# Cross attention: another static order of the steps, over eight slots, with six exponential buffers

## The diff under test

`steps()` writes the list in another order. The loop over pairs of slots is replaced by a string of tokens for one quad: M is `max`, S is `scores`, W is `weigh`, G is `max_rows` and `gather`, J is the next `key` or `value` job, X is an output or query step in those quads that have one, K is `stack_k`, C is `combine`. The number of `max`, `scores`, `weigh`, `key`, `value` and `query` steps stays as it was.

- Before, two slots are S M W W S M and then one side step (G, or a job if there is one). After, a quad is the string `ORDER`.
- Runs of whole-array steps (W, G, J, X) between runs of partial-row steps (M, S): in a quad without X the new string has six, thus twelve changes; the old list has four pairs W W, one G and two jobs in a quad, seven runs apart, thus fourteen changes.
- `weigh` comes up to four slots behind its `scores` (before: two), and the exponentials have six buffers (before: four).
- The maxima run 17 slots ahead (before: 18).
- The keys and values of item 0 come in a block ahead of the first `max` (before: between the first maxima), and the queries of batch elements 1 to 3 come in quads of the batch element before (before: between the first maxima).

```diff
@@ -269,8 +269,12 @@
     NU = 3
     NV = 2
     UNITS = 3
-    NE = 4
-    LEAD = 18
+    NE = 6
+    LEAD, ROWS_AT = 17, 10
+    AHEAD = (13, 14)
+    OUT_AT, QUERY_AT = (2, 3), (5, 9)
+    ORDER = ("M W W G M S M W W S M C K J M S S W W S C M X W W C S S M J M S").split()
+    BEHIND = 4
 
     def __init__(self, c, name, ctx_t, wq, wk, wv, wo, bq, bk, bv, bo, kscratch, load=None):
         super().__init__(c)
@@ -340,13 +344,21 @@
 
     def filling(self):
 
-
         values = lambda i: [("value", i, t) for t in range(self.KT // 2)]
-        queries = lambda b: [("query", b, mt) for mt in range(2)]
-        first = values(0)
-        out = self.keys(0, 1) + first[0:2] + queries(1) + first[2:4] + queries(2) + queries(3)
+        out = []
         for i in range(1, self.ITEMS):
             out += self.keys(i, 0) + self.keys(i, 1) + values(i)
+        return out
+
+    def follow(self, step):
+
+        out = [step]
+        if step[0] == "value" and step[2] % 2 == 1:
+            m = 2 * (step[1] + 1) + step[2] // 2
+            out += [("split", m)] if m < 2 * self.ITEMS else []
+            out += [("ctx", m + 2)] if m + 2 < 2 * self.ITEMS else []
+        if step[0] == "query" and step[2] == 1:
+            out.append(("stack_q", step[1]))
         return out
 
     def steps(self):
@@ -360,50 +372,66 @@
             out += keys[0:1] + [("split", 1), ("norm",)] + keys[1:2]
             out += queries[0:1] + [("stack_k", 0)] + queries[1:] + [("stack_q", 0), ("rest_k",)]
         out += [("ctx", 2), ("ctx", 3), ("late",)]
-        total = self.SLOTS * self.ITEMS
-        batch = self.SLOTS * self.NKB
+        for step in self.keys(0, 1) + [("value", 0, t) for t in range(self.KT // 2)]:
+            out += self.follow(step)
+            if step == ("key", 0, 1, 1):
+                out.append(("stack_k", 1))
+        total, quads = self.SLOTS * self.ITEMS, 4 * self.ITEMS
+        per_batch = 4 * self.NKB
         jobs = self.filling()
-        outputs = [(batch * (b + 1) + at, (kind, b)) for b in range(B)
-                   for at, kind in ((18, "turn_out"), (22, "project_out"))]
-        for t in range(-self.LEAD, total + 24, 2):
-            top = t + self.LEAD
-            quad, at = divmod(t, 8)
-            side = []
-            if at == 0 and 0 <= quad + 1 < 4 * self.ITEMS:
-                side.append(("max_rows", quad + 1))
-            if at == 0 and 0 <= quad - 2 < 4 * self.ITEMS:
-                side.append(("gather", quad - 2))
-            if not side and outputs and outputs[0][0] <= t:
-                side.append(outputs.pop(0)[1])
-            while len(side) < (2 if t < 0 else 1) and jobs and self.may_fill(jobs[0], t):
-                side.append(jobs.pop(0))
-            for odd in range(2):
-                if 0 <= t + odd < total:
-                    out.append(("scores", t + odd))
-                if top < total:
-                    out.append(("max", top + odd))
-                if odd == 0:
-                    out += [("weigh", n) for n in (t - 2, t - 1) if 0 <= n < total]
-            if top < total and top % 8 == 6:
-                out.append(("place_max", top // 8))
-            for step in side:
-                out.append(step)
-                if step[0] == "value" and step[2] % 2 == 1:
-                    m = 2 * (step[1] + 1) + step[2] // 2
-                    out += [("split", m)] if m < 2 * self.ITEMS else []
-                    out += [("ctx", m + 2)] if m + 2 < 2 * self.ITEMS else []
-                if step[0] == "query" and step[2] == 1:
-                    out.append(("stack_q", step[1]))
-            unit, at_u = divmod(t + 32, 16)
-            if at_u == 0 and 2 <= unit < 2 * self.ITEMS:
-                out.append(("stack_k", unit))
-            if t == 2 - self.LEAD:
-                out.append(("stack_k", 1))
-            if quad >= 2 and at >= 2:
-                b, kb = divmod((quad - 2) // 4, self.NKB)
-                if kb == self.NKB - 1 and b < B:
-                    out.append(("combine", b, (quad - 2) % 4, at // 2 - 1))
-        assert not jobs and not outputs
+        extra = {}
+        for b in range(B):
+            for at, kind in zip(self.OUT_AT, ("turn_out", "project_out")):
+                extra[per_batch * (b + 1) + at] = kind, b
+            if b + 1 < B:
+                for mt, at in enumerate(self.QUERY_AT):
+                    extra[per_batch * b + at] = "query", b + 1, mt
+        top = 0
+
+        def maximum():
+            steps = [("max", top)]
+            return steps + [("place_max", top // 8)] if top % 8 == 7 else steps
+
+        while top < self.LEAD:
+            out += maximum()
+            top += 1
+            if top == self.ROWS_AT:
+                out.append(("max_rows", 0))
+            if top in self.AHEAD:
+                out += self.follow(jobs.pop(0))
+        for quad in range(quads + 4):
+            scores, weighs, parts = 8 * quad, 8 * quad - self.BEHIND, 0
+            b, kb = divmod((quad - 2) // 4, self.NKB)
+            summing = quad >= 2 and kb == self.NKB - 1 and b < B
+            for token in self.ORDER:
+                if token == "M" and top < total:
+                    out += maximum()
+                    top += 1
+                elif token == "S":
+                    if scores < total:
+                        out.append(("scores", scores))
+                    scores += 1
+                elif token == "W":
+                    if 0 <= weighs < total:
+                        out.append(("weigh", weighs))
+                    weighs += 1
+                elif token == "G":
+                    if quad + 1 < quads:
+                        out.append(("max_rows", quad + 1))
+                    if 0 <= quad - 2 < quads:
+                        out.append(("gather", quad - 2))
+                elif token == "K" and quad % 2 == 0 and quad // 2 + 2 < 2 * self.ITEMS:
+                    unit = quad // 2 + 2
+                    assert all(k in out for k in self.keys(unit // 2, unit % 2))
+                    out.append(("stack_k", unit))
+                elif token == "J" and jobs and self.may_fill(jobs[0], scores):
+                    out += self.follow(jobs.pop(0))
+                elif token == "X" and quad in extra:
+                    out += self.follow(extra.pop(quad))
+                elif token == "C" and summing:
+                    out.append(("combine", b, (quad - 2) % 4, parts))
+                    parts += 1
+        assert not jobs and not extra and top == total
         return out
 
     def may_fill(self, job, t):
```

## The program it belongs to

```python
x: (4, 256, 256)         # B, S, D; 16 heads of 16
ctx_1024: (4, 4096, 256) # the context
q = heads(layernorm(x) @ Wq + bq)
k, v = heads(ctx @ Wk + bk), heads(ctx @ Wv + bv)
scores = einsum("bhqd,bhkd->bhqk", q, k) / sqrt(16)
x = x + merge(einsum("bhqk,bhkd->bhqd", softmax(scores), v)) @ Wo + bo
```

## Baseline

| | |
|---|---|
| time, median of 3 runs | 4344.85 us |
| the profiled execution's own time | 4319.2 us |
| its span | 4317.4 us |
| granted TensorE clock, mean | 0.972 |
| TensorE (PE) busy | 3977.4 us, 92% |
| VectorE (DVE) busy | 3008.9 us, 70% |
| ScalarE (ACT) busy | 2808.3 us, 65% |
| GpSimd (POOL) busy | 1810.4 us, 42% |
| `max` reductions on VectorE, L759 | 1024, 1247.5 us |
| exponentials on ScalarE, L683 | 1024, 1030.1 us |

### Its profile

How to read it: one execution, slowest core, us unless ns; L and a number is a source line. 1 busy time by engine, 2 the same in 40 slices (tenths; PEclk the granted TensorE clock), 3 DMA queues, 4 the chain that set the end, 5 groups by cost and what they waited for, 6 DMA issues and landing times. The chain is left out here.

```text
span 4317.4 us, 81181 instructions
## 1 busy us (share of the span) xinstructions
PE 3977.4 (92%) x30224; PEld 2838.1 (66%) x30224; DVE 3008.9 (70%) x6897; ACT 2808.3 (65%) x5769; POOL 1810.4 (42%) x1862
## 2 busy tenths in 40 slices
PE   5999999988979999999999999976999999976999
PEld 3555555545757888888878888864555555544877
DVE  4777777776777777667676676644777777767845
ACT  2777777777967776777777777733766777764422
POOL 3333322303557565555555555523322232202654
PEclk7999999999989999999999999997999999997999
DMA  6666656536020101011100011017666665522365
GB/s 166 124 119 112 113 113 114 103 60 219 1 77 5 35 27 35 15 37 35 34 28 21 31 35 35 16 39 160 116 114 109 119 113 114 103 39 63 95 193 187
DMA packets 208193, 353.22 MB, mean 82 GB/s; under 512 B 26927, under 2 KB 110564, under 8 KB 205745
## 3 DMA queue, kind: packets, MB, share of 16 engines
q1 hardware_dynamic: 200217, 337.64, 35.3%
q0 software_dynamic: 7584, 10.39, 0.7%
HBM read 256.70 MB, written 114.98 MB: 86 GB/s over the span
## 5 line engine op out<-in xcount | busy, mean ns | idle before, releaser
L759 DVE TENSOR_REDUCE xa_m_part<-xa_unit 128x2 f32<-128x1024 f32 x1024 | 1247.5, 1224 | 511.2 <-PE xa_unit L907 510.0
L683 ACT ACTIVATE xa_ex<-xa_unit 128x1024 f32<-128x1024 f32 x1024 | 1030.1, 1019 | 258.5 <-PE xa_unit L891 253.2
L921 PE MATMUL xa_pv<-xa_ex,xa_vs 128*17 128x256 f32 x8192 | 546.3, 383 | 7.2 <-ACT xa_ex L683 7.0
L907 PE MATMUL xa_unit<-xa_ks,xa_q_base 48*128 48x512 f32 x2048 | 436.0, 424 | 117.3 <-ACT xa_ex L683 85.9
L1068 POOL TENSOR_SCALAR lt_p<-lt_p,lt_stat 128x192 f32<-128x192 f32 x384 | 354.5, 923 | 446.5 <-DVE lt_stat L1058 446.0
L891 PEld LDWEIGHTS xa_unit<-xa_q_base,xa_ks 50*128 50x128 f32 x4096 | 311.6, 185 | 315.9 <-issue 242.6
L891 PE MATMUL xa_unit<-xa_q_base,xa_ks 50*128 50x256 f32 x4096 | 501.0, 324 | 10.6 <-DVE xa_m_part L759 6.3
L1921 PE MATMUL lt_bank<-lt_wp,lt_xt 128*128 128x512 f32 x1728 | 467.7, 413 | 12.9 <-DVE lt_xt L1749 6.2
L1078 ACT ACTIVATE lt_p<-lt_p,lt_stat 128x128 f32<-128x128 f32 (+1 forms) x768 | 321.7, 420 | 154.4 <-DVE lt_stat L1053 151.8
L1921 PEld LDWEIGHTS lt_bank<-lt_wp,lt_xt 128*128 128x128 f32 x1728 | 316.7, 193 | 78.6 <-DVE lt_xt L1749 9.5
L618 POOL TENSOR_SCALAR xa_m_neg<-xa_m_blk 128x8 f32<-128x8 f32 x128 | 29.7, 232 | 777.0 <-DVE xa_m_blk L770 777.0
(11 more groups left out here) (334 smaller groups left out, 7908.1 us busy)
## 6 DMA issues: line engine op xcount, KB each, us to landing
xa_ks<-keys SPq DMA_DIRECT2D x372, 256.0 KB, 8.6
keys<-xa_kp SPq DMA_DIRECT2D x128, 512.0 KB, 3.3
xa_cx<-in_ctx_t SPq DMA_DIRECT2D x64, 512.0 KB, 6.0
lt_u<-in_lt_wqkv SPq DMA_DIRECT2D x54, 256.0 KB, 3.5
places<-in_moe_blank SPq DMA_DIRECT2D x47, 258.0 KB, 8.7
moe_xs<-places SPq DMA_DIRECT2D x47, 258.0 KB, 3.1
lt_w<-in_lt_w SPq DMA_DIRECT2D x6, 1408.0 KB, 6.0
xa_q_base<-xa_m_rows SPq DMA_DIRECT2D x512, 2.0 KB
```

The source lines that it names most:

```text
L683: act.activation(x.ex[:, n % x.NE, :, :], x.place_of[step][:, :, :].rearrange("p o (j s) -> p (o j) s", j=2), ACT.Exp).then_inc(*x.ex_done ...
L759: dve.tensor_reduce(x.m_part[:, i % 2, qt, 2 * pair:2 * pair + 2, ch:ch + 1], x.place_of[step][:, :, :], AX.X, ALU.max).then_inc(*x.dve_ou ...
L907: mm = pe.matmul(bank[:, odd, :], x.q_base[rows, pair, b * S + qt * P:b * S + (qt + 1) * P], x.ks[unit % x.NU][rows, pair % 4, ch * 512:(c ...
L921: mm = pe.matmul(x.pv[32 * j:32 * j + x.VW, 0:S], x.vs[:, i % x.NV, kt, 4 * g + j, :], x.ex[:, n % x.NE, 2 * (j % 2) + j // 2, :], start=( ...
```

## Expected

The prediction took TensorE to bound the two cross attentions and summed 4345 - 26 (changes) - 51 (waits) - 2 (start) to about 4266 us, with a range of 4210 to 4335 us.

## On the chip

Run time went down by 4.3%.

The kernel after takes 4159.22 us (median of 4 runs, 4147.84 to 4161.52) against 4345.12 us before: a ratio of 0.9569, 95% interval 0.9552 to 0.9585, thus 186 us less.

What follows compares the result with a forecast made beforehand.

Steps and rivals of the forecast that it cites:

- TensorE bounds the two stages: Both cross attentions: between 200 and 900 us TensorE is busy 670.55 of 700 us, VectorE 533.95, ScalarE 494.27.
- Two changes fewer between partial-row and whole-array matmuls: TensorE in each quad: a change costs about 0.1 us, so two fewer save 0.2 us, about 26 us in all.
- The waits: Waiting in each quad: most of TensorE's idle 0.59 us and some hidden waiting go, 0.4 us per quad, 51 us.
- Each unit is free when its next user comes: Three PSUM units under the new string: each free in time, mostly with 0.1 to 0.5 us to spare.
- The start is even: Start of a stage: item 0's keys and values fill a TensorE wait, one slot of lead goes, about 2 us saved.
- The strongest way to the other side, margins too thin: PSUM units in each quad: lateness adds 0.8 us against 0.6 saved, about 4370 us; chance of slower by over 0.3%: 0.08.

## Afterwards

### Why the prediction was right in its direction and wrong in its size

The two cross attentions work in quads of eight slots, 64 quads to a stage. On TensorE each slot has a `max`, a `scores` and a `weigh` step; `max` and `scores` (the unit steps) fill the same three PSUM units, which VectorE's reductions and ScalarE's exponentials drain.

The main cause of the outcome is the order of the steps inside a quad, which took away TensorE's waits for these three units. With nothing but the old pattern of pairs put back into the kernel after, the time rose by 3.6%, about 152 us beside the 186 us that the change gained. The second cause is the start of each stage: with the queries of the later batch elements put back there, the time rose by about 46 us.

- **TensorE bounds the two stages.** Right. It is busy 599.4 of 600 us after, and a quad away from the ends of a batch element fell from 13.9 us on average (14.8, 14.8, 13.9 and 12.2 us in turn) to 12.65 us with the same work in it.
- **Two changes fewer between partial-row and whole-array matmuls save 0.2 us a quad, 26 us in all.** The size is about right (0.13 us a quad, 17 us, by what the other terms leave), but it is the small term. A quad with two jobs in the kernel after with its old pairs put back (13.92 us) and one of after (12.65 us) hold the same 7.67 us of weighings, jobs and transposes, read from start to start; `max` and `scores` take 6.25 us in the old pairs and 4.98 us in the new string. Of the 1.27 us between them, 0.94 us are lost where two pairs stand unparted (four steps take 2.06 us; 1.12 us is my estimate without the wait, from a run of three at 0.89 us and one step more at 0.23 us), 0.20 us in the pair behind the transposes (0.86 against 0.66 us; its `max`, too, starts 1.62 us after the `scores` whose unit it takes), and 0.13 us are left for the two changes. The Trainium skill (TensorEngine Tiling (Array Packing), Key Properties) says that a change of the tiling mode drains TensorE; the `max` that took 0.33 us ahead of a `weigh` and 0.23 us ahead of a `scores` agrees, though no row shows the drain itself. That changes are not what decides was shown by a string with ten of them, which puts six unit steps in a row: it took 1.0159 times as long as the kernel before.
- **The waits give back 0.4 us a quad, 51 us in all.** This is the step that failed most. The mechanism was right, the size was not: the waits were 1.14 us a quad (0.94 and 0.20 us, above), and times 128 quads about 146 us. The prediction took the 0.59 us that the profile prints as TensorE's idle time for nearly all of the waiting, and gave the hidden part no size of its own. But matmul ends are modelled, and a stall prints less idle time than it takes, or none: before, the `max` that started 1.05 us after the step ahead of it, a stall of 0.81 us, showed 0.66 us, and in a run where whole-array work stood behind each pair a `scores` lost 0.31 us and its matmuls showed nothing (the weight load of the next step showed 0.35 us). The Trainium skill (Perfetto Trace Analysis, the note at its opening) says that matmul busy time is a bad metric for how close a kernel is to its roofline, since matmuls are pipelined, and names the busy share of the weight loads as a better one. These traces agree: between 200 and 800 us matmuls were busy 574.9 us before and 599.4 after, 4% more, and weight loads 338.1 and 370.5 us, 10% more, while a quad became 9% shorter. Adding up clean steps by their starts would have shown it: before, four pairs with their weighings at 2.32 us, two jobs at 1.59 us and the transposes at 0.53 us are 13.0 us, and the quad took 14.0 us.
- **Each unit is free when its next user comes.** Right for the new string, but for the last three quads of a stage. In every kernel that was run, a step that takes the unit of a `scores` starts 1.61 us after it or later. The limit seen most, 1.62 us, is 0.54 us to the start of the exponential, 1.02 us of it and 0.06 us back. Before, 113 and 114 steps in the two stages stood at this limit (1.64 us or less), after 6 and 6. In a regular quad of after no step comes sooner than 1.88 us after the one whose unit it takes, since runs are of two or three unit steps (three being the number of units) and 0.98 us or more of whole-array work parts them. Behind a `max`, whose reduction takes 1.22 us, the margin is smaller: the shortest such distance in any run is 1.71 us.
- **The start is even, about 2 us.** Wrong: each stage began its exponentials 24.5 us earlier, 49 us in all. The prediction looked at item 0's keys and values, which fill a wait, and passed over the six `query` steps that left the start. Those go through the same two staging buffers and the same in-order DMA queue as the keys. Between 40 and 100 us GpSimd waited 29.5 us before for staging writes to land, and not at all after. TensorE stood idle 11.78 and 4.84 us there before, behind evictions that had themselves waited 13.43 and 9.59 us for GpSimd. With the queries back at the start GpSimd waited 30.5 us for such writes, and the first exponential came at 101.4 instead of 75.4 us. In their new places they cost about 1.1 us a step, 13 us in all.
- **The strongest way to the other side, margins too thin.** It did not come to pass in this string, but a string with one job moved shows that it is real: with six unit steps in a row the kernel was 1.6% slower than the kernel before, the fourth and fifth of them waiting for an exponential.
- **Six buffers of exponentials** were given no term, and the size is within the noise: with four buffers the kernel took 0.9584 of the time before against 0.9569 with six, and the intervals overlap.

As a sum: the prediction had 26 + 51 + 2 = 79 us. The runs show about 17 for the changes, about 146 for the waits, 49 for the start, and some 13 us back for the queries in the quads; that is 199 us against 186 measured. Most of what remains is that the last five quads of a stage, which run out of jobs and maxima, had little to gain: they took 61.2 us before and 60.3 us after in the first stage, where five regular ones would have gained 6 us.

Not tested alone are the `weigh` steps that may come four slots behind their `scores`, and the evenly spread jobs. Both stayed in the run with the old pairs, so they do not bring the gain by themselves; whether the new order could do without them is not shown.

### What to carry to other kernels

Where TensorE feeds a few PSUM units that other engines drain, write down the distance in time from each filling to the step that takes the same unit again, and compare it with the whole round trip (here 1.62 us behind a `scores`); let runs of such steps be no longer than the number of units, and part them with work that goes elsewhere and lasts long enough (0.3 us did not help, 0.98 us did). To size such waits, sum clean steps from start to start and subtract from the period, do not trust the printed idle time of TensorE's matmuls, and look at the rows of its weight loads too. And take out of a stage's start all that passes through shared staging buffers but is needed only later, but look where it goes: in the kernel before, with its old order, the same queries put into later quads made some of these take up to 22.7 us and the kernel 0.7% slower.

### What the runs showed of the hardware that was not expected

- A stalled matmul step can print no idle time in its matmuls' rows: a `scores` lasted 0.65 us from start to start instead of 0.34, and only the weight load behind it showed 0.35 us of waiting.
- The distance from the start of a `scores` to the start of the next step in its PSUM unit was never below 1.61 us in eight kernels.
- A `scores` step of four 256-column matmuls took 0.34 us as the first of a run behind whole-array work and 0.24 us behind a `max`. A run of two took 0.66 us and a run of three 0.89 us, so the third step of a run costs only 0.23 us.
- With two staging buffers and the queries at the start of a stage, GpSimd waited 30.5 us for three staging writes to land, and a 0.2 us step behind these waits in its order put the second quad's maxima off by 28 us (101.98 against 73.94 us).
